# A graph-attention kernel: row gathers that find each node's last edge move from the edge stage to the node stage

## What was changed

The tile of a node's last edge is found at the very start of `node_pass`, by marks and matmuls. The first destinations of the 1664 tiles are loaded once, 13 per partition, and split into a row (node number divided by 98, the partition that holds the node) and a column. VectorE writes 0/1 marks in bfloat16: "tile begins in row p" (`at_row`), "tile begins before row p" (`over_row` by `is_gt`), "its column lies before column n" (`under_col`). 26 matmuls of 128x99 sum them over all tiles, and the count less one is the tile number. The gathers and counts are then done inside `node_pass`, `place` at the start of `edge_pass`, and ScalarE's sign passes go.

```diff
@@ node_pass, SP: ahead of load(0, 0)
+            sp.dma_start(first_i[:, :], dst_first.rearrange("o (p c) -> (o p) c", c=NCH)).then_inc(first_in, 16)
+            sp.dma_start(ramp[:, :], env["ramp_in"].to_broadcast([P, P])).then_inc(first_in, 16)
...
-            sp.dma_start(first_i[:, :], dst_first[:, 0:T].to_broadcast([P, T])).then_inc(first_in, 16)
@@ node_pass, TensorE
+            pe.wait_ge(marks_ready, 4)
+            for c in range(NCH):
+                nc.tensor.matmul(tiles_ps, at_row[:, c, :], under_col[:, c, :], start=c == 0, stop=False)
+            for c in range(NCH):
+                m = nc.tensor.matmul(tiles_ps, over_row[:, c, :], ones[:, :], start=False, stop=c == NCH - 1)
+            m.then_inc(tiles_counted, 1)
             pe.wait_ge(consts, 16 * NLOAD)
             turn(0, 0)
+            pe.wait_ge(tiles_ready, 2)
             turn(1, 1)
@@ node_pass, GpSimd
+            def batch(m):
+                pool.wait_ge(tiles_ready, 2)
+                need(pool, rows_used, m - 1)
+                pool.sem_inc(pool_turns, 1)
+                for j in range(LB):
+                    pool.indirect_dma_start(out=rows_i[:, m % 2, j * P:(j + 1) * P], out_offset=None, in_=dst_rows,
+                                            in_offset=bass.IndirectOffsetOnAxis(
+                                                ap=tile_i[:, m * LB + j:m * LB + j + 1], axis=0)
+                                            ).then_inc(rows_in[m % 2], 16)
...
-            pool.wait_ge(first_in, 16)
-            nc.gpsimd.tensor_copy(first_f[:, :], first_i[:, :]).then_inc(pool_made, 1)
+            batch(0)
+            batch(1)
             pool.wait_ge(parts_ready, 2)
             nc.gpsimd.tensor_copy(near[:, 0, :], high_i).then_inc(near_ready, 1)
             nc.gpsimd.tensor_copy(near[:, 1, :], low_i).then_inc(near_ready, 1)
+            for m in range(2, NB):
+                batch(m)
@@ node_pass, VectorE
+            def mark_tiles():
...
+                nc.vector.tensor_tensor(at_row, *against(P, row), ALU.is_equal).then_inc(marks_ready, 1)
+                nc.vector.tensor_tensor(over_row, *against(P, row), ALU.is_gt).then_inc(marks_ready, 1)
+                dve.wait_ge(first_step, 5)
+                nc.vector.tensor_tensor(under_col, *against(NN, col), ALU.is_gt).then_inc(marks_ready, 1)
+            def take_tiles():
+                dve.wait_ge(tiles_counted, 1)
+                nc.vector.tensor_scalar(tile_f[:, :], tiles_ps, -1.0, 0.0, ALU.add, ALU.max).then_inc(tiles_ready, 1)
+                dve.wait_ge(tiles_ready, 1)
+                nc.vector.tensor_copy(tile_i[:, :], tile_f[:, :]).then_inc(tiles_ready, 1)
...
+            mark_tiles()
             node_stats(0, 0, 0)
+            take_tiles()
             node_stats(1, 0, 1)
...
-            with dve.Fori(1, NSTEP // 2 - 2) as w:
-                pair(w, 2)
-            pair(NSTEP // 2 - 2, 1)
-            pair(NSTEP // 2 - 1, -1)
+            for w in range(1, NSTEP // 2):
+                pair(w, min(2, 2 * (NSTEP // 2 - 1 - w) - 1))
+                count(w - 1)
             dve.wait_ge(step, 18)
             dve.wait_ge(power_ready, 1)
             nc.vector.tensor_tensor(att, by_chunk(power), by_chunk(keep), ALU.mult).then_inc(pa_ready, 1)
+            for m in range(NSTEP // 2 - 1, NB):
+                count(m)
@@ edge_pass, ScalarE
-                    if g == 3:
-                        count_tiles(QUAD * h + q)
@@ edge_pass, VectorE: ahead of over_units(dve, unit); place() stood last before
+            nc.vector.scalar_tensor_tensor(out=last_f[:, :], in0=tile_f[:, :], scalar=float(P), in1=cnt[:, :],
+                                           op0=ALU.mult, op1=ALU.add).then_inc(step, 1)
+            dve.wait_ge(step, 1)
+            nc.vector.tensor_tensor(has[:, :], last_f[:, 1:NN], last_f[:, 0:NT], ALU.is_gt)
+            place(0, NT)
@@ edge_pass, VectorE, after the units
-            for m in range(4):
-                count(m)
             join_ends()
-            for m in range(4, NB - 1):
-                count(m)
             join_fix()
-            count(NB - 1)
-            dve.wait_ge(rows_used, NB)
```

More of the change, by code:

```diff
@@ L363, in _, with against @@
             nc.vector.memset(zeros[:, :], 0.0).then_inc(zeros_ready, 1)
+            nc.vector.memset(ones[:, :], 1.0).then_inc(marks_ready, 1)
+            def mark_tiles():
+                part, row, col = (first_f[:, k, :] for k in range(3))
+                def against(n, tile):
+                    return ramp[:, 0:n].unsqueeze(1).to_broadcast([P, NCH, n]), tile.unsqueeze(2).to_broadcast([P, NCH, n])
+                dve.wait_ge(first_in, 32)
+                nc.vector.tensor_copy(part, first_i[:, :]).then_inc(first_step, 1)
+                dve.wait_ge(first_step, 1)
+                nc.vector.tensor_scalar(row, part, 1.0 / NT, 0.5 / NT - 0.5, ALU.mult, ALU.add).then_inc(first_step, 1)
+                dve.wait_ge(first_step, 2)
+                nc.vector.tensor_copy(first_i[:, :], row).then_inc(first_step, 1)
+                dve.wait_ge(first_step, 3)
+                nc.vector.tensor_copy(row, first_i[:, :]).then_inc(first_step, 1)
+                dve.wait_ge(first_step, 4)
+                nc.vector.scalar_tensor_tensor(out=col, in0=row, scalar=-float(NT), in1=part, op0=ALU.mult, op1=ALU.add
+                                               ).then_inc(first_step, 1)
+                nc.vector.tensor_tensor(at_row, *against(P, row), ALU.is_equal).then_inc(marks_ready, 1)
+                nc.vector.tensor_tensor(over_row, *against(P, row), ALU.is_gt).then_inc(marks_ready, 1)
+                dve.wait_ge(first_step, 5)
+                nc.vector.tensor_tensor(under_col, *against(NN, col), ALU.is_gt).then_inc(marks_ready, 1)
@@ L677, in _ @@
             over_units(pool, unit)
[L680 to L685, removed]
-                    pool.indirect_dma_start(out=rows_i[:, b, j * P:(j + 1) * P], out_offset=None, in_=dst_rows,
-                                            in_offset=bass.IndirectOffsetOnAxis(ap=tile_b[:, b, j:j + 1], axis=0)
-                                            ).then_inc(rows_in[b], 16)
-            pool.wait_ge(tiles_ready, 1)
[L691 to L696, removed]
             for b in range(2):
@@ L702, in _ @@
                                     ).then_inc(fix_in, 16)
-            batch(NB - 1, 0)
             pool.wait_ge(fixed_ready, 1)
@@ L1127, in _ @@
             dve.wait_ge(heads_summed, NGRP)
-            for m in range(4):
-                count(m)
             join_ends()
-            for m in range(4, NB - 1):
-                count(m)
             join_fix()
-            count(NB - 1)
-            dve.wait_ge(rows_used, NB)
-            nc.vector.scalar_tensor_tensor(out=last_f[:, :], in0=tile_f[:, :], scalar=float(P), in1=cnt[:, :],
-                                           op0=ALU.mult, op1=ALU.add).then_inc(step, 1)
-            dve.wait_ge(step, 3)
-            nc.vector.tensor_tensor(has[:, :], last_f[:, 1:NN], last_f[:, 0:NT], ALU.is_gt)
-            place(0, NT)
 def out_pass(nc, env):
```

90 lines of the change are left out of this document (40 added, 50 removed).

## The computation

```
h = relu(layernorm(x));  q = h @ Wq.T + bq;  v = h @ Wv.T + bv;  k = edge_h @ Wk.T + bk
in_m, out_m, diag_m = sum(q[src]*k), sum(q[dst]*k), sum(q[src]*q[dst])       # per head
score = (segsoftmax(in_m) + segsoftmax(out_m) + segsoftmax(diag_m)) * distance**lam
out = x + leaky_relu(segment_sum(score * v[dst], dst) @ Wo.T + bo)
```

## Baseline

| | us |
|---|---|
| median of 3 runs (2582.9 to 2594.54) | 2586.23 |
| the profiled execution | 2590.05 |
| its span, first to last instruction | 2588.2 |
| node pass, to the edge pass's first DMA issue | 145.51 |
| edge pass, to the out pass's first DMA issue | 2265.68 |
| out pass | 177.0 |

### Its profile

The page is one execution under the profiler, slowest core; times in us unless marked ns, Lnnn a source line. Parts: engine busy times, 40 slices in busy tenths (PEclk is TensorE's granted clock), DMA queues, the critical chain, the costliest instruction groups (busy, mean ns, idle before and its releaser), DMA issues. The chain is left out here.

```text
span 2588.2 us, 51273 instructions
## 1 busy us (share of the span) xinstructions
PE 1985.3 (77%) x14844; PEld 1094.5 (42%) x14844; DVE 1485.8 (57%) x2064; ACT 1316.7 (51%) x2539; POOL 1824.3 (70%) x1888
## 2 busy tenths in 40 slices
PE   4558888889888988888988888888889888810244
PEld 3424444444444444444444444444444444400133
DVE  6526665566565666655655665555656556632455
ACT  3525565566555655555655565555656555600000
POOL 3057777777777777777777777777777777777553
PEclk8879999999999999988989999989999899955555
DMA  4677766777666766676766666767666676421244
GB/s 168 239 185 222 217 193 189 202 200 215 198 181 205 203 198 209 184 205 190 214 199 199 197 199 198 202 179 212 198 193 201 195 214 194 133 65 47 76 150 136
DMA packets 282323, 479.00 MB, mean 185 GB/s; under 512 B 88003, under 2 KB 200525, under 8 KB 268862
## 3 DMA queue, kind: packets, MB, share of 16 engines
q1 hardware_dynamic: 205566, 290.54, 37.5%
q0 software_dynamic: 59616, 119.35, 19.2%
q10 hardware_dynamic: 16992, 67.77, 6.6%
HBM read 391.12 MB, written 86.28 MB: 184 GB/s over the span
## 5 line engine op out<-in xcount | busy, mean ns | idle before, releaser
L671 POOL DMA_INDIRECT qsrc<-q_tab,idx_sb x1664 | 1604.5, 964 | 602.0 <-issue 496.8
L937 DVE SCALAR_TENSOR_TENSOR prod<-k_ps,bk_col,kq 128x512 f32<-128x512 f32 x416 | 309.8, 745 | 621.7 <-PE lg_ps L720 590.2
L941 DVE TENSOR_TENSOR prod<-qs_ps,kq 128x1024 f32<-128x1024 f32 x416 | 506.6, 1218 | 206.9 <-PE qs_ps L766 179.4
L756 PE MATMUL qd_ps<-onehot,window 64*128 64x128 f32 x6656 | 524.6, 301 | 0.0
L743 PE MATMUL k_ps<-ea_sb,wk_sb 128*128 128x512 f32 x832 | 509.8, 697 | 1.8 <-DMA ea_sb<-in_ea 1.8
L824 ACT ACTIVATE onehot<-sq_ps 128x512 f32<-128x512 f32 x416 | 246.7, 593 | 470.3 <-PE sq_ps L731 449.9
L756 PEld LDWEIGHTS qd_ps<-onehot,window 64*128 64x128 f32 x6656 | 440.2, 202 | 96.2 <-issue 94.6
L766 PE MATMUL qs_ps<-ident,qsrc 128*128 128x128 f32 x1664 | 281.7, 294 | 244.4 <-DMA qsrc<-q_tab,idx_sb 242.4
L766 PEld LDWEIGHTS qs_ps<-ident,qsrc 128*128 128x128 f32 x1664 | 182.8, 146 | 522.3 <-issue 501.1
L831 ACT ACTIVATE kq<-k_ps,bk_col 128x512 f32<-128x512 f32 x416 | 285.9, 687 | 191.8 <-PE k_ps L743 189.4
L720 PE MATMUL lg_ps<-prod,heads 128*32 128x384 f32 x3328 | 369.6, 517 | 0.0
(11 more groups left out here) (149 smaller groups left out, 1301.4 us busy)
## 6 DMA issues: line engine op xcount, KB each, us to landing
ea_sb<-in_ea SPq DMA_DIRECT2D x104, 1024.0 KB
window<-q_tab SPq DMA_DIRECT2D x1664, 64.0 KB
state<-rows ACTq DMA_DIRECT2D x104, 576.0 KB
pa_sb<-pa_tab SPq DMA_DIRECT2D x104, 258.0 KB
qsrc<-q_tab,idx_sb POOLq DMA_INDIRECT x1664
xs<-in_x SPq DMA_DIRECT2D x28, 448.0 KB, 4.4
q_tab<-qs SPq DMA_DIRECT2D x14, 448.0 KB, 2.5
v_tab<-vs SPq DMA_DIRECT2D x14, 448.0 KB, 3.4
```

Source lines behind the costliest of these rows:

```text
L671: pool.indirect_dma_start(out=qsrc[:, r, j, :], out_offset=None, in_=q_tab, in_offset=bass.IndirectOffsetOnAxis(ap=idx_sb[:, q, g * GRP + ...
L756: t = nc.tensor.matmul(qd_ps[:, half, w_, :], window[k, r, w_, s, :], onehot[k, m % 2, at:at + P], start=s == 0, stop=s == SLOT - 1)
L937: nc.vector.scalar_tensor_tensor(out=prod[:, g % 2, 2, :], in0=k_ps[:, :], scalar=bk_col[:, 0:1], in1=kq[:, g % 2, 1, :], op0=ALU.add, op1 ...
L941: nc.vector.tensor_tensor(prod[:, g % 2, 0:2, :], qs_ps[:, :].unsqueeze(1).to_broadcast([P, 2, GRP * P]), kq[:, g % 2, :, :], ALU.mult).th ...
```

## Measured

The kernel now needs 2.6% less time.

The changed kernel takes 2520.9 us (median of 8 runs, 2516.0 to 2524.5), the kernel before 2586.45 in the same runs: a ratio of 0.9736, 95% interval 0.9722 to 0.9751. I had predicted 2501 with a range of 2480 to 2530. The direction held, and GpSimd's work moved as meant; the gain is 65.5 us and not 85. The profiled execution took 2518.4 us.

What follows compares the result with a forecast made beforehand. GpSimd's gather issue was taken to bound the edge loop, and its 99 row gathers the edge pass's tail. 2590.05 - 116.3 + 2 + 29.2 = 2505.0 us profiled, 2501 against the median; range 2480 to 2530.

Steps and rivals of the forecast that it cites:

- What is set free: Tail of the edge pass: without row gathers and counts the out pass begins at 2294.9, not 2411.19; -116.3 us.
- The start: Node pass start: marks and matmuls delay the second statistics and the `bases` load by 0 to 5 us; +2 taken.
- my lower bound of 2.9: Node pass start: 26 matmuls of 99 columns cost 2.9 us in proportion to columns, 7.4 at full price; 4 taken.
- The gathers: Node pass: seven batches at GpSimd's 14.4 us each, VectorE at 14.1, end at 168.0 and the pass at 174.7; +29.2 us.
- The edge loop gains nothing: Rival in the edge loop: ScalarE's relief removes GpSimd's 10.1 us of waits for TensorE; about 2491 us, chance 0.12.
- Both rivals on held gathers: Node pass: VectorE's lock holds half the row gathers (about 2556 us, chance 0.07) or all (about 2611, chance 0.04).
- The argument against them: Most VectorE work between counts does not read two SBUF tensors; mean gathers of 0.964 and 1.012 us are far off.
- uncovered stores: End of the node pass: penalty table's last store lands at 161.5, hidden by 11 us; up to 8 us uncovered allowed.
- the forecast alone: Whole kernel: the main case without rivals, 2501 us, chance 0.76, with its own spread of 2488 to 2522.

Runs made afterwards that it cites:

- fillers: The changed kernel with 32 identity transposes on TensorE, their result unread, ahead of each pair's first transposes; 2514.1 us in one run.
- The last experiment: Comparison split into eleven one-tensor instructions, against the kernel with counts behind pairs, scatter in out pass, two conversions on ScalarE; 2495.3 us, ratio 0.9649.

## Looking back

### Why the prediction was right, and where it missed

**What is set free.** The chain was rebuilt rightly from the rows of before: the transposes of the ends are done 24.3 us behind the last gather of q (24.1 predicted), `join_fix` 31.25 behind it (31.1), the scatter lands at 33.7 as predicted. The step that failed is "From the last instruction to the next pass's first DMA takes 2411.19 - 2409.42 = 1.8 us". It took the end of VectorE's work for what releases the next pass. What releases it is the last DRAIN to end, GpSimd's already in the kernel before, where it ran beside the last count and `place`. With these gone it stands bare: 7.2 us from the scatter's landing (8.4 from the end of its row), 5.4 more than the 1.8. Moving the scatter took it away.

**The start.** Pair 1 ended at 65.58, not 63.63: +1.95 for +2. The size came out, the way did not, which is luck: `bases` was issued at 16.61, and the first transposes (20.18) waited for ScalarE's normalised rows instead; the first bias additions came 3.2 us late (32.76 against 29.55), and by the end of pair 1 part of that was won back. The 26 matmuls took 2.35 us, below my lower bound of 2.9. `place` ran beside the edge pass's first loads, and the penalty table's last store landed about 16 us ahead of the pass's end.

**The gathers.** The step that failed is "VectorE needs a pair, 63.63 to 74.41 = 10.8 us, and a count, 3.3 us: 14.1 us": the count was right, the pair 12.9. I had seen that what stands behind the count is held back, but not that the engine which then waits comes back at its lower clock. It cost GpSimd 7.2 us of waits ahead of batches 3 to 6. With 0.8 for the later start of batch 2, 1.3 for its gathers from there (77 x 1.326 us against 7 x 14.4), and 1.7 for leaving (8.4 against 1.6 + 3.3 + 1.8), that is 11.0; rounding in the prediction makes it 10.5. "A count is not hidden in VectorE's waits inside a pair" holds for a count behind the pair; a few lines higher about half of it is hidden (12.3 us for pair and count, against 10.6 for a pair alone).

The Trainium skill ("TensorE: Matmul & The Clock Gate", section "Part 1: The HAM clock gate") has the rule that the slow clock is the default and activity releases it. The trace agrees: 0.56 granted behind 6.04 us without work, 1.00 where fillers stood in that gap.

**The rivals.** The edge loop gains nothing, and putting the sign passes back changed nothing. Both rivals on held gathers were priced on the right mechanism and the wrong count: eleven of the 99 gathers lasted longer than 1.0 us (1.14 to 2.29), five beside a comparison, five beside VectorE's work on the edge data and the penalty table, and the first of all. With the 0.30 to the next that is 1.35 us a gather, not 2.02 or 2.74. The argument against them held too: beside bias additions and statistics gathers last 0.94. The Trainium skill ("SBUF — State Buffer", section "SBUF: two separate sides") has the rule that a VectorE instruction with two SBUF inputs can lock the port pair it shares with GpSimd, against a GpSimd instruction that reads SBUF. The last experiment agrees for the comparison (1.83 us beside it, at most 1.06 beside its new form; a gather takes its indices from `tile_i` in SBUF). The page's 3.1 us for a held DMA is not reached here: the longest row gather of all runs lasted 2.66.

**The range.** That 2520.9 lies inside 2480 to 2530 is in part luck. Both misses cost time: the pace of 16.1 us lay outside the 14.1 to 15.2 that I had allowed, and the end of the edge pass missed by 5.4 us where I had allowed 3. The 8 us set aside for uncovered stores were not needed, and the spread that I gave for the forecast alone, 2488 to 2522, holds the result by 1 us.

The out pass's -2.05 us was not predicted, and no run separates it from the few us by which profiles of one kernel differ.

### What to carry to other kernels

Before putting work into a gap of one engine, look at what the engines behind it then do: here a pause of 6 us made TensorE return at its lower clock in every pair behind a count, and a count placed where its engine waits anyway cost less of that, though not nothing. Where a chain is shortened, ask what was hidden at its old end: an interval measured from the last visible instruction need not belong to that instruction. And let no indirect DMA be the last thing before a barrier if it can as well be the first thing behind it.

### What the runs showed of the hardware

- In all eleven traces the node pass and the edge pass were left 0.23 to 0.25 us after the last engine's DRAIN had ended. Where GpSimd's was the last, the next pass began 8.40 to 8.42 us after the end of its last indirect DMA (nine node passes, six edge passes: 187.16 - 178.76, 2341.65 - 2333.23, 178.48 - 170.07, 176.55 - 168.14, 168.28 - 159.87 and others), but 11.0 us after it in the kernel before (2411.19 - 2400.20). Where the last indirect DMA had ended 9.2 us before, the pass was left 0.3 us after VectorE's last instruction. What GpSimd does in its DRAIN, and why it lasted longer in the kernel before, no run shows.
- One comparison of two SBUF tensors (1.62 us) held one row gather, which ended 0.82 us behind it and lasted up to 2.38 us in place of 0.94; eleven that read one SBUF tensor and a scalar per partition (2.26 us) held none by more than 0.12. One-tensor instructions of 1664 elements in 1.0 to 1.1 us held two, to 1.93 and 1.57.
- A scatter of 128 rows landed 2.2 us after its issue alone and 5.8 to 6.5 beside four loads of 448 KB.
